# A graph network's first layer computed with features on the partitions, its rows turned back for the statistics

**Trace summary.** How to read it: one execution, slowest core, us unless ns; L and a number is a source line. 1 busy time by engine, 2 the same in 40 slices (tenths; PEclk the granted TensorE clock), 3 DMA queues, 4 the chain that set the end, 5 groups by cost and what they waited for, 6 DMA issues and landing times. The chain is left out here.

```text
span 1514.7 us, 37179 instructions
## 1 busy us (share of the span) xinstructions
PE 1230.6 (81%) x9235; PEld 1107.8 (73%) x9260; DVE 1036.9 (68%) x3100; ACT 1091.4 (72%) x4266; POOL 834.4 (55%) x842
## 2 busy tenths in 40 slices
PE   1799999999999999999996789989587776454552
PEld 0699999999999999999995667777455554344441
DVE  3688888888888898778785477777355563444442
ACT  0367777777777789999998599999699993333332
POOL 2277777777777665565564655543377703333333
PEclk9999999999999999999999799999799997878786
DMA  4344434444344333434433799998699962323230
GB/s 112 103 131 133 136 135 135 135 138 131 126 138 138 118 127 126 146 127 143 136 118 114 227 290 295 289 289 288 205 291 297 296 206 77 102 88 101 93 98 28
DMA packets 142051, 242.61 MB, mean 160 GB/s; under 512 B 29766, under 2 KB 31816, under 8 KB 141846
## 3 DMA queue, kind: packets, MB, share of 16 engines
q1 hardware_dynamic: 129173, 216.85, 43.4%
q0 software_dynamic: 12800, 24.85, 6.4%
HBM read 146.47 MB, written 96.54 MB: 160 GB/s over the span
## 5 line engine op out<-in xcount | busy, mean ns | idle before, releaser
L857 POOL TENSOR_TENSOR x<-v,ln_raw 128x512 f32<-128x512 f32 x123 | 128.9, 1048 | 201.3 <-DVE inv L766 199.9
L1035 ACT ACTIVATE junk<-bank 128x128 f32<-128x128 f32 x592 | 179.9, 443 | 69.7 <-PE bank L1004 69.7
L1145 POOL DMA_INDIRECT out_dram<-results,out_idx x100 | 98.5, 985 | 196.8 <-ACT results L1045 121.9
L1001 PE MATMUL bank<-wbuf,x1T 128*128 128x128 f32 x1184 | 202.6, 297 | 0.0
L999 PE MATMUL bank<-bias_rows,ones 96*128 96x512 bf16 x148 | 61.5, 416 | 164.8 <-ACT results L1045 115.0
L1001 PEld LDWEIGHTS bank<-wbuf,x1T 128*128 128x128 f32 x1184 | 190.3, 213 | 6.5 <-issue 0.3
L733 DVE BATCH_NORM_STATS2 ln_raw<-results 128x6 f32<-128x256 f32 x492 | 182.4, 418 | 3.7 <-ACT results L687 3.7
L1045 ACT ACTIVATE x<-bank,nmean,inv 128x128 f32<-128x128 f32 x392 | 173.8, 734 | 2.5 <-DVE nmean L1083 2.5
L865 POOL TENSOR_TENSOR xb<-xg,bias 128x512 f32<-128x512 f32 x123 | 159.5, 1297 | 7.9 <-PE bank L602 7.9
L1035 ACT ACTIVATION_READ_ACCUMULATOR junk<-bank 128x1 f32 x592 | 158.3, 374 | 0.0
L782 DVE SCALAR_TENSOR_TENSOR v<-bank,inv,xb 128x128 f32<-128x128 f32 x492 | 137.9, 343 | 28.3 <-PE bank L609 27.8
(11 more groups left out here) (162 smaller groups left out, 3491.2 us busy)
## 6 DMA issues: line engine op xcount, KB each, us to landing
x_table<-x SPq DMA_DIRECT2D x122, 256.0 KB, 2.1
h_table<-results SPq DMA_DIRECT2D x122, 256.0 KB, 2.1
rows<-h_table SPq DMA_DIRECT2D x122, 256.0 KB
xg<-x_table SPq DMA_DIRECT2D x122, 256.0 KB, 3.4
xg<-in_x_dram SPq DMA_DIRECT2D x97, 256.0 KB, 2.7
out_dram<-x SPq DMA_DIRECT2D x97, 256.0 KB, 3.9
inv_count<-inv_line SPq DMA_DIRECT2D x50, 256.0 KB, 4.1
rows<-x_table SPq DMA_DIRECT2D x25, 256.0 KB
```

Source lines behind the costliest of these rows:

```text
L857: Q.tensor_tensor(x1[:, n % 3], v3[:, n % 2], on_rows(ln_part(1 - at.i % 2, 1)[:, 2]), ALU.subtract).then_inc(x1_centred, 1)
L1001: mm = pe.matmul(zb[:, j * F:(j + 1) * F], x1T[:, n % 2, j * F:(j + 1) * F], wr_e if edge else wr1, start=False, stop=j == J - 1 and not edge)
L1035: nc.scalar.activation(junk[:, j, :], bank[2 + n % 6][:, j * F:(j + 1) * F], ACT.Square, accum_out=ssq[:, n % 2, j:j + 1]).then_inc(ssq_re ...
```

**Old kernel.**

- time, median of 3: 1513.22 us (1512.76 to 1514.96)
- profiled execution: 1516.82 us, span 1514.7 us
- busy over the span: PE 81%, DVE 68%, ACT 72%, POOL 55%
- busy in 300 to 500 us (mixed rounds): PE 96%, DVE 88%, ACT 72%, POOL 73%
- busy in 680 to 760 us (all-node rounds): PE 100%, DVE 80%, ACT 96%, POOL 58%
- rounds in 300 to 500 us: 31 (31 runs of the once-a-round xb instruction)
- granted TensorE clock in both stretches: 1.00

**Task.**

```python
# layer 0
agg = segment_sum(edge_attr, dst)                       # (50000, 128)
h = concat([x, agg, broadcast(u)], 1)                   # (50000, 272)
h = layer_norm(relu(h @ W1 + b1), g1, be1)
h = layer_norm(relu(h @ W2 + b2), g2, be2)
x = layernorm(x + h @ W3 + b3)
# layer 1: two sage convolutions
def sage(x):
    mean = segment_mean(x[src], dst)
    out = mean @ Wl.T + bl + x @ Wr.T
    return out / max(norm(out), 1e-12)
x = layernorm(x + relu(sage(relu(sage(x)))))
```

**Change tried.** Layer one's product is made with the weights as the stationary operand, so its output has features on the partitions and rows in the columns; one 512-column product replaces four of 128, and a second one adds the edge sums. The bias becomes a per-partition column of the activation, and the bias matmul of layer one goes. ScalarE's relu now writes the stationary operand of the second layer directly (three buffers), and the copy behind the transposes goes. The transposes remain, but turn that operand back into rows in PSUM, where VectorE takes the statistics; these statistics move behind the second layer's scaling in VectorE's order. In rounds after the edges, one VectorE instruction replaces ScalarE's four that make the sage rows h1. A few lines of setup are left out here.

```diff
@@ -230,8 +231,10 @@
         rows = sb("rows", [P, 3, J, F])
 
         early = wide[:, 0:10 * G].rearrange("p (b r n) -> p b r n", b=5, r=2)
-        xT, r1T = [early[:, b] for b in range(2)]
-        r1, z2, h1 = [early[:, b].rearrange("p r (j f) -> p r j f", j=J) for b in (2, 3, 4)]
+
+        xT = early[:, 0]
+        r1T = early[:, 1:3].rearrange("p b r n -> p (b r) n")
+        z2, h1 = [early[:, b].rearrange("p r (j f) -> p r j f", j=J) for b in (3, 4)]
         junk = sb("junk", [P, 4, F])
         ssq = sb("ssq", [P, 2, J])
 
...
@@ -481,6 +484,10 @@
         def stored1(n, ring, kinds=("node", "tail", "edge")):
 
             return 16 * sum(S.kind(m) in kinds for m in range(n % ring, n + 1, ring)) if n >= 0 else 0
+
+        def after_edges(at):
+
+            return at.i >= 3 * EG + DEPTH1
 
         def row_of(list_, first, size):
             return list_.rearrange("(a e) -> a e", a=1)[:, bass.ds(first, size)].to_broadcast([P, size])
...
@@ -559,10 +566,10 @@
                 def body(at):
                     n = at.i - 3
                     if S.kind(n) is not None:
-                        at.wait(pe, r1T_done, lambda i: i - 2)
+                        at.wait(pe, r1_done, lambda i: i - 2)
                         at.wait(pe, z2_done, lambda i: i - 3)
                         for j in range(J):
-                            mm = pe.matmul(bank[2][:, j * F:(j + 1) * F], r1T[:, n % 2, j * F:(j + 1) * F], w2c, start=True, stop=True)
+                            mm = pe.matmul(bank[2][:, j * F:(j + 1) * F], r1T[:, n % 3, j * F:(j + 1) * F], w2c, start=True, stop=True)
                         mm.then_inc(y2_ready, 1)
                     n = at.i - 1
                     if S.kind(n) is not None:
...
@@ -571,13 +578,11 @@
                         at.wait(pe, r1_done, lambda i: i - 1)
                         if edge:
                             at.wait(pe, agg_done, lambda i: S.upto(i - 1, "edge"))
-                        pe.matmul(bank[1][:, :], ones3[:, :], on_all(bias_rows[:, 2]), start=True, stop=False)
-                        for j in range(J):
-                            to = bank[1][:, j * F:(j + 1) * F]
-                            mm = pe.matmul(to, xT[:, n % 2, j * F:(j + 1) * F], w1x, start=False, stop=j == J - 1 and not edge)
-                            if edge:
-                                sums = aggT[:, (n % 6) // 3, :].rearrange("p (i j) -> p j i", j=J)[:, j, :]
-                                mm = pe.matmul(to, sums, w1e, start=False, stop=j == J - 1)
+                        to = bank[1][:, :].rearrange("p (j i) -> p j i", j=J)
+                        mm = pe.matmul(to, w1x, xT[:, n % 2, :].rearrange("p (j i) -> p j i", j=J), start=True, stop=not edge)
+                        if edge:
+                            sums = aggT[:, (n % 6) // 3, :].rearrange("p (i j) -> p j i", j=J)
+                            mm = pe.matmul(to, w1e, sums, start=False, stop=True)
                         mm.then_inc(y1_ready, 1)
                     if at.i == 1:
                         pe.wait_ge(ends_ready, 1)
...
@@ -585,10 +590,10 @@
                     n = at.i - 2
                     if S.kind(n) is not None:
                         at.wait(pe, r1_done, lambda i: i - 1)
-                        at.wait(pe, r1T_done, lambda i: i - 2)
                         at.wait(pe, r2T_done, lambda i: i - 4)
-                        for j in range(J):
-                            mm = pe.transpose(bank[3][:, j * F:(j + 1) * F], r1[:, n % 2, j, :], identity[:, :])
+                        at.wait(pe, ln1_raw, lambda i: i - 2)
+                        for j in range(J):
+                            mm = pe.transpose(bank[3][:, j * F:(j + 1) * F], r1T[:, n % 3, j * F:(j + 1) * F], identity[:, :])
                         mm.then_inc(r1_turned, 1)
                     n = at.i
                     if S.kind(n) is not None:
...
@@ -632,7 +637,7 @@
                     n = at.i - 4
                     if S.kind(n) is not None:
                         at.wait(pe, r2_done, lambda i: i - 3)
-                        at.wait(pe, r1T_done, lambda i: min(i - 1, L1))
+                        at.wait(pe, ln1_raw, lambda i: min(i - 1, L1))
                         for j in range(J):
                             mm = pe.transpose(bank[3][:, j * F:(j + 1) * F], z2[:, n % 2, j, :], identity[:, :])
                         mm.then_inc(z2_turned, 1)
...
@@ -669,11 +674,6 @@
                             at.wait(act, var_done, lambda i: nodes(i - 9))
                             ins = nc.scalar.activation(std[:, at.i % 2, 12:16], var[:, at.i % 2, 12:16], ACT.Sqrt)
                         ins.then_inc(std_done, 1)
-                    n = at.i - 2
-                    if S.kind(n) is not None:
-                        at.wait(act, r1_turned, lambda i: i - 1)
-                        at.wait(act, y2_ready, lambda i: i - 3)
-                        nc.scalar.copy(r1T[:, n % 2, :], bank[3][:, :]).then_inc(r1T_done, 1)
                     n = at.i
                     if S.kind(n) is not None:
                         at.wait(act, x_turned, lambda i: i + 1)
...
@@ -682,11 +682,10 @@
                     n = at.i - 1
                     if S.kind(n) is not None:
                         at.wait(act, y1_ready, lambda i: i)
-                        at.wait(act, r1_turned, lambda i: i - 2)
-                        at.wait(act, ln1_raw, lambda i: i - 2)
-                        nc.scalar.activation(r1[:, n % 2].rearrange("p j f -> p (j f)"), bank[1][:, :], ACT.Relu).then_inc(r1_done, 1)
+                        at.wait(act, y2_ready, lambda i: i - 3)
+                        nc.scalar.activation(r1T[:, n % 3, :], bank[1][:, :], ACT.Relu, bias=b1_col[:, :]).then_inc(r1_done, 1)
                     n = at.i - 9
-                    if S.kind(n) in NODES:
+                    if S.kind(n) in NODES and not after_edges(at):
                         at.wait(act, inv_done, rounds)
                         at.wait(act, h1_out[n % 2], lambda i: stored1(i - 11, 2, NODES))
                         for j in range(J):
...
@@ -750,10 +749,6 @@
                         link(V.scalar_tensor_tensor(out=span_g, in0=starts, scalar=carry, in1=e_g, op0=ALU.max, op1=ALU.subtract))
                         link(V.tensor_scalar(span_g, span_g, -1.0, 1.0, ALU.mult, ALU.add))
                         V.reciprocal(span_g, span_g).then_inc(counts_inverted, 1)
-                    n = at.i - 2
-                    if S.kind(n) is not None:
-                        at.wait(dve, r1_done, lambda i: i - 1)
-                        row_stats(at, 0, r1[:, n % 2], ln1_raw)
                     if S.kind(at.i - 9) in NODES:
                         at.wait(dve, ssq_done, lambda i: J * S.upto(i - 9, *NODES))
                         V.tensor_scalar(var[:, par, 12:16], ssq[:, (at.i - 9) % 2, :], NORM_EPS * NORM_EPS, None, ALU.max).then_inc(var_done, 1)
...
@@ -773,6 +768,10 @@
                             ins = V.scalar_tensor_tensor(out=z2[:, n % 2, j, :], in0=bank[2][:, j * F:(j + 1) * F],
                                                          scalar=inv[:, par, j:j + 1], in1=bias2[:, :], op0=ALU.mult, op1=ALU.add)
                         ins.then_inc(z2_done, 1)
+                    n = at.i - 2
+                    if S.kind(n) is not None:
+                        at.wait(dve, r1_turned, lambda i: i - 1)
+                        row_stats(at, 0, bank[3][:, :].rearrange("p (j f) -> p j f", j=J), ln1_raw)
                     n = at.i - 5
                     if S.kind(n) is not None:
                         at.wait(dve, y3_ready, lambda i: i - 4)
...
@@ -784,6 +783,11 @@
                         ins.then_inc(v3_done, 1)
                         at.wait(dve, v3_done, lambda i: i - 4)
                         row_stats(at, 2, v3[:, n % 2], ln3_raw)
+                    n = at.i - 9
+                    if S.kind(n) in NODES and after_edges(at):
+                        at.wait(dve, h1_out[n % 2], lambda i: stored1(i - 11, 2, NODES))
+                        V.scalar_tensor_tensor(out=h1[:, n % 2], in0=bank[5 + n % 2][:, :].rearrange("p (j f) -> p j f", j=J), scalar=0.0,
+                                               in1=over_row(inv[:, par, 12:12 + J]), op0=ALU.max, op1=ALU.mult).then_inc(h1_done, 1)
                     if S.kind(at.i) == "edge":
                         e = (at.i % 6) // 3
                         first = at.value(lambda i: (S.upto(i, "edge") - 1) * G)
```

More of the change, by code:

```diff
@@ L170, in build @@
                                  for i in range(3)]
-        bias_wide, bias_tmp = [spare[:, (12 + 3 * i) * F:(15 + 3 * i) * F].rearrange("p (w f) -> p w f", w=3) for i in range(2)]
+        bias_wide, bias_tmp = [spare[:, (12 + 2 * i) * F:(14 + 2 * i) * F].rearrange("p (w f) -> p w f", w=2) for i in range(2)]
         centre = spare[:, 18 * F:19 * F]
-        bias_part = spare[:, 19 * F:19 * F + 9 * F // 2].bitcast(BF16).rearrange("p (a w f) -> p a w f", a=3, w=3)
```

(18 more changed lines are left out.)

**Predicted.** TensorE was taken to bound the rounds before; after, VectorE the mixed and TensorE the all-node rounds. Savings of 34 us mixed and 10 all-node, 44 in all, gave 1469 us, range 1448 to 1492.

**After the run.** Slower: a run takes 0.75% more time than it did.

The kernel got slower: 1525.03 us (median of four runs, 1523.51 to 1525.75) against 1513.15 (four runs), a ratio of 1.0075 with a 95% interval of 1.0057 to 1.0092. The forecast was 1469. The profiled execution took 1525.0 us with a span of 1522.9.

The account below looks back on a forecast made before the run.

Parts of the forecast that it names:

- the busiest engine sets the new round: First phase: VectorE sets mixed rounds at 6.0 us with waits, saving 34 us; TensorE all-node rounds at 5.5, saving 10.
- The price of the edge product: Edge rounds: eight strided-weight passes, 2.5 us, become one strided product of at most 1.1; 1.4 saved, 0.47 per mixed round.
- The price of the new first product: Each first-phase round: product with bias, 1.11 us, becomes one 512-column product without bias matmul, 0.87; 0.24 saved.
- VectorE did not take over: Mixed rounds: VectorE, unchanged at 5.71 us plus waits, was to become the limit as TensorE fell to about 5.5.
- The length of the old mixed round: Mixed part before the change, 300 to 500 us: 31 rounds in that stretch, 6.45 us a round.
- The risk named in the forecast: Statistics and transposes wait for each other: 0.75 us more on VectorE's round, mixed 6.45, all-node 6.0, time 1525; slower 0.06.

**Why the prediction was wrong.**

The forecast was 1469 us, 44 less; measured were 1525.03, 12 more. The main cause of the slower time is a wait that the change puts between VectorE and TensorE. The turned rows of layer one (transposed on TensorE) now stay in PSUM bank 3 until VectorE has read their statistics, and the next turn into that bank, of the second layer's rows, waits for it. VectorE reads them behind its scaling, which waits for the reciprocal, which follows a variance from ScalarE's squares, which follow ScalarE's copy of that next turn. So the round became a closed chain: one all-node round is 5.79 us with TensorE not full, 5.76 before. With a bank of their own in these rounds, and nothing else, a round took 5.51 us and the kernel 1512.98. With the statistics moved ahead of the reciprocal everywhere, it took 1505.7. The main cause of the missing gain, beside this chain, is the price of the strided edge product: with its operand read side by side the kernel took 1502.19 (a run that leaves out the order of the sums).

- **The step that failed first is that the busiest engine sets the new round.** The forecast had TensorE at 5.5 us in the all-node rounds and VectorE under it at 5.28, with ScalarE out of the way. These amounts were about right, but a sum of work per engine sees no chain across them. Between 100 and 500 us TensorE stood 23.9 us before the second turn into bank 3, in some 20 groups of three mixed rounds, about 1.1 us in one round of three, and only 3.8 instead of 11.1 for VectorE's running sums of the edges. The waits thus grew by (23.9 + 3.8 - 11.1) / 20 = 0.83 us per three rounds; the shorter product saved 3 x 0.25 = 0.75. That balance is 0.08 us, and three rounds grew by 0.18 (19.88 against 19.70); the other 0.10 is not accounted for.
- **The price of the edge product was wrong on both sides.** The forecast took 2.5 us away in an edge round, from the busy time of the eight passes over strided weights, and put at most 1.1 back: 1.4 saved. The passes overlap their neighbours: the block of the edge round was 2.98 us, 1.87 more than the 1.11 of a round without edges. The strided product that replaced them then took 1.78 us, not 1.1, and the block 2.74. So an edge round saved 0.24 us, no more than any other round. Read side by side, the product took 0.86 us and the kernel 22.8 us less, so this term was worth half the forecast's gain.
- **The price of the new first product was right.** From the bias matmul's start to the turn's start a round spent 1.11 us; the 512-column product takes 0.86 (701.28 to 702.14 us in the timeline after), 0.25 saved where 0.24 was forecast.
- **VectorE did not take over.** The forecast made it the limit of the mixed rounds. Between 300 and 500 us it was busy for 170.5 of 200 us, before 176.9. In the all-node rounds, with the sage rows taken off it again, the kernel took 1525.8 us: that half of the change is worth nothing here, since the work lies where VectorE waits for ScalarE's squares anyhow.
- **The length of the old mixed round was read a little short.** The forecast counted 31 rounds into 200 us, 6.45 us each; start to start it was 19.70 / 3 = 6.57. Taken from 6.57, the same new round of 6.0 would have promised a larger gain, so this is not why the forecast failed.
- **The risk named in the forecast held in part, and its time, 1525, is partly luck.** It said that the statistics wait in mid-round for the turns, and the next turns into the bank for the statistics, and that this might add 0.75 us to VectorE's round. The second wait is the one above, 23.9 us between 100 and 500 us. The first was small there: 2.5 us in all.

```profile
DVE ln_raw L732 <- PE bank L596: 2.5, 11, 0.3
```

The 0.75 us was a guess and its split was off: mixed rounds came to 6.63 us and not 6.45, all-node rounds to 5.79 and not 6.0. Slower was given a chance of 0.06; the forecast did not follow the chain to where it closes, though all its steps stood in the diff's waits and the order of the text.

With the sums side by side, the statistics ahead of the reciprocal in the mixed rounds and a bank of their own after them, the kernel took 1477.5 us. So of the 56 us between forecast and result, 47.5 lie in those two causes. The other 8.5 were not followed up, but they do not lie in the steady rounds: these were shorter than before the change by 1.41 us per three mixed rounds and 0.25 per all-node round, which over 25 such threes and 36 all-node rounds makes 44 us, the forecast's own gain, where the kernel as a whole gained 35.6.

**What to carry to other kernels.**

When a change lets another engine read a shared buffer straight from where it was copied out before, list who writes the buffer next, and follow that wait through every engine until it comes back to itself; if the sum of the chain exceeds the busiest engine's round, the chain is the round. A read that frees a buffer belongs as early in its engine's order as its data allow, or the buffer needs a double. Price a matmul by start to start in the timeline, not by the busy sum of overlapping records, and take the price of a strided operand from a row with that stride.

**What was not expected of the hardware.**

- A moving f32 operand (the one that streams through TensorE) cost twice as much here at a stride of 16 bytes: 1.78 us start to start for 512 columns, against 0.86 with the same amount read side by side, at a granted clock of 1.00 in both. The Trainium skill's "Advanced Engine Details and Errata", section "SBUF Cachelines", says that SBUF has 16-byte lines and that accesses which each touch another line pay a penalty; it gives no amount. The run with the sums side by side agrees, and its 0.92 us is the amount here.
- The strided operand cost the same here whichever side it was on. Taken as the edge round's block less that of a round without edges, it was 1.87 us for eight passes with strided weights and contiguous moving data before, and 1.88 us (2.74 - 0.86) for two strided passes with contiguous weights after. Before, the load of strided weights took 320 ns a time and of contiguous ones 194, between 300 and 500 us.
- VectorE's statistics were no dearer from PSUM (419 ns an instruction on a bank) than from SBUF (420 ns on ScalarE's result), between 300 and 500 us.
